# Seven normalizations moved into the blocks that use them, with changed experts, preparation, scan and output stages

## The chip, the cores and the metric

One core of a Trainium2 chip runs the whole program. The metric is the device time of one execution in microseconds, the median of several.

## The reference

Eight residual layers over `x` of 2048 tokens by 128 features, all float32. Each has the form `x = x + f(layernorm(x))`. `f` is in turn: attention with 16 heads of 8, a GELU feed-forward, attention with 16 heads of 64, a gated feed-forward, attention over three neighbours, a top-1 mixture of experts, a neural memory, and a top-2 mixture of experts.

The changed stages compute this:

```python
# top-1 experts (L2_ffn)
logits = xt @ router_w + router_b
probs = softmax(logits);  gate = max(probs);  idx = argmax(probs)
out_all = einsum('th,ehd->ted', xt, expert_w) + expert_b
y = gate * out_all[idx]

# neural memory (L3_attn), D = 32, chunks of 64 tokens
k, v, q = (causal_dwconv(hidden @ W.T, taps, bias) for each)     # 4 taps
alpha, eta, theta = means of sigmoid, sigmoid, softplus of hidden @ W.T + b
for each chunk:
    g = grad of sum((silu(k @ W1.T) @ W2.T - v) ** 2), clipped by its norm
    S = eta * S - theta * g;  W = (1 - alpha) * W + S             # per token
    out = silu(q @ W1t) @ W2t
out = rms_normalized(out @ Wo.T) * norm_g * (hidden @ gW.T + gb)
```

## The kernel before

X stays in SBUF as 16 tiles of 128 tokens by 128 features, and the eight layers run one after the other, each in one or more blocks with a barrier between blocks. Ahead of each layer a block of its own normalizes X: VectorE writes 16 normalized tiles, TensorE transposes them into PSUM, and ScalarE copies four chunks of 512 tokens into `xnT`, while the queue of SyncE loads the layer's weights. The experts stage computes all eight experts' products for each tile and adds each, times its one-hot weight, into X on VectorE. The memory layer is a preparation block (projections, convolution, and the scans that give the coefficients), a scan block of 32 chunks that depend on each other, and an output block. Within a block the engines run their own instruction streams, ordered by semaphores.

Of the kernel before, what the change touches and what calls it, by code (L numbers as in the profile page):

```python
# [9 lines left out]
U32 = mybir.dt.uint32  # L10
# [5 lines left out]
P = 128  # L16
# [174 lines left out]
def norm_semaphores(sem):  # L191

    return {n: sem(f"norm_{n}") for n in ("normed", "transposed")}


def norm_stage(nc, tag, r, s, X, xnT, ident, moments, load):

    with ExitStack() as ctx:
        sb, ps, _ = stage_memory(nc, ctx, tag)
        xn = sb("xn", [P, NT, D])
        tp = ps("tp", [P, NC, CW])
        with nc.Block() as block:  # L205
            @block.sync
            def _(sp):
                load(sp)

            @block.vector  # L210
            def _(dve):
                if r in LATE_MOMENTS:
                    for c in range(NC):
                        moments.sums(dve, c)
                    moments.roots(dve, 0, NC)
                for t in range(NT):
                    nc.vector.tensor_scalar(xn[:, t, :], X[:, t, :], moments.mv[:, t, 0:1], moments.rstd[:, t:t + 1],
                                            ALU.subtract, ALU.mult).then_inc(s["normed"], 1)

            @block.scalar  # L220
            def _(act):
                for c in range(NC):
                    act.wait_ge(s["transposed"], r * NT + TPC * (c + 1))
                    nc.scalar.activation(xnT[:, c * CW:(c + 1) * CW], tp[:, c, :], ACT.Copy)

            @block.tensor
            def _(pe):
                for t in range(NT):
                    pe.wait_ge(s["normed"], r * NT + t + 1)
                    nc.tensor.transpose(tp[:, t // TPC, (t % TPC) * P:(t % TPC + 1) * P], xn[:, t, :],  # L230
                                        ident[:, :]).then_inc(s["transposed"], 1)


# [32 lines left out]
def l0_attend(nc, ctx, W, norm, xnT, vals, ident, ones, V, QS, KS):  # L266
# [14 lines left out]
    norm(load_weights)  # L281
# [42 lines left out]
    with nc.Block() as block:  # L324
        @block.tensor
        def _(pe):
# [58 lines left out]

            pe.wait_ge(w_loaded, 16)
            pe.wait_ge(b_loaded, 32)
            for key in plan[0]:
                mx_task(key)
# [13 lines left out]
        def _(act):  # L403
            act.wait_ge(b_loaded, 32)
# [42 lines left out]
        def _(dve):  # L447
# [5 lines left out]

            for c in range(NC):
                split_low(c)
# [43 lines left out]
        def _(sp):  # L499
# [26 lines left out]

            place(0)
# [79 lines left out]
def l0_ffn(nc, W, norm, X, xnT, ones, moments):  # L607

    NB = F0 // P
    with ExitStack() as ctx:  # L610
# [13 lines left out]
        norm(load)  # L624
# [5 lines left out]
        with nc.Block() as block:  # L630
            @block.tensor
            def _(pe):
                pe.wait_ge(loaded.sem, loaded.all)
# [22 lines left out]
            def _(act):  # L656
                act.wait_ge(loaded.sem, loaded.all)
# [7 lines left out]
            def _(dve):  # L665
                dve.wait_ge(loaded.sem, loaded.all)
# [19 lines left out]
def l1_attention(nc, W, norm, X, xnT, ident, ones):  # L686
# [5 lines left out]
    with ExitStack() as ctx:  # L692
# [18 lines left out]
        norm(load)  # L711
# [337 lines left out]
def l1_ffn(nc, W, norm, X, xnT, ones, F, fs):  # L1049

    NB = F1 // P
    with ExitStack() as ctx:
# [11 lines left out]
        norm(load)  # L1064
# [8 lines left out]
        with nc.Block() as block:  # L1073
            @block.tensor
            def _(pe):
                pe.wait_ge(scaled, 2)
# [10 lines left out]
                for n in range(NC * NB):  # L1087
                    c, b = divmod(n, NB)
                    if n >= 2:
                        pe.wait_ge(h_done, n - 1)  # L1090
# [9 lines left out]
            def _(act):  # L1100
                for n in range(NC * NB):
# [21 lines left out]
            def _(dve):  # L1123
                dve.wait_ge(loaded.sem, loaded.all)
# [28 lines left out]
def l2_attention(nc, W, norm, X, xnT, ident, ones, moments):  # L1153
# [7 lines left out]
    with ExitStack() as ctx:  # L1161
# [18 lines left out]
        norm(load)  # L1180
# [38 lines left out]
        with nc.Block() as block:  # L1219
            @block.tensor  # L1220
            def _(pe):
                pe.wait_ge(loaded.sem, loaded.all)

                def project(*keys):
                    for key in keys:
                        i, c = key
                        n = slot[key]
                        if n >= 4:
                            pe.wait_ge(act_read, n - 3)
                        src = xnT if i == XP else xp  # L1230
# [74 lines left out]
            def _(act):  # L1305
                act.wait_ge(loaded.sem, loaded.all)
# [59 lines left out]
            def _(dve):  # L1366
                link = Chain(dve, dve_order)
                dve.wait_ge(loaded.sem, loaded.all)
# [96 lines left out]
def l2_ffn(nc, W, norm, X, xnT, ident, ones):  # L1465

    with ExitStack() as ctx:
# [15 lines left out]
        norm(load)  # L1483
# [3 lines left out]
        top = sb("top", [P, NT, E8])  # L1487
        index = sb("index", [P, NT, E8], U32)
        indexf = sb("indexf", [P, NT])
        mask = sb("mask", [P, NT, E8])  # L1490
        maskT = sb("maskT", [E8, NT, P])
        lg = ps("lg", [P, NT, E8])
        mt = ps("mt", [P, 2, CW])
        po = ps("po", [P, 4, CW])
        lg_full, shifted, expd, dve_order = sem("lg_full"), sem("shifted"), sem("expd"), sem("dve_order")
        mask_done, mt_full, mt_read = sem("mask_done"), sem("mt_full"), sem("mt_read")
        po_full, added, biases_full, biased = sem("po_full"), sem("added"), sem("biases_full"), sem("biased")
        topped = sem("topped")
        HALF = E8 // 2
        units = [(2 * p + j, h) for p in range(NT // 2) for h in range(2) for j in range(2)]  # L1500

        def adds_of(u):
            return E8 * (u // 2) + (E8 if u % 2 else E8 - 1)

        with nc.Block() as block:
            @block.tensor
            def _(pe):
                pe.wait_ge(loaded.sem, loaded.all)
                for t in range(NT):
                    last = nc.tensor.matmul(lg[:, t, :], xnT[:, t * P:(t + 1) * P], rw[:, :], start=True, stop=True)  # L1510
                last.then_inc(lg_full, 1)

                def experts(u):
                    t, h = units[u]
                    if u >= 4:
                        pe.wait_ge(added, adds_of(u - 4))
                    nc.tensor.matmul(po[:, u % 4, :], xnT[:, t * P:(t + 1) * P], ew[:, HALF * h:HALF * (h + 1), :],
                                     start=True, stop=True).then_inc(po_full, 1)
# [17 lines left out]
                for u in range(4):  # L1536
                    experts(u)
                pe.wait_ge(mask_done, 1)
                for u in range(4, len(units)):
                    experts(u)  # L1540
                    if u % 8 == 5:
                        turn(u // 8)
                    if u % 8 == 7:
                        biases(u // 8)

            @block.scalar
            def _(act):
                act.wait_ge(shifted, 1)
                nc.scalar.activation(e[:, :, :], e[:, :, :], ACT.Exp).then_inc(expd, 1)
                for c in range(NC):  # L1550
                    act.wait_ge(mt_full, c + 1)
                    nc.scalar.activation(maskT[:, TPC * c:TPC * (c + 1), :],
                                         mt[0:E8, 0, :].rearrange("e (t p) -> e t p", p=P), ACT.Copy).then_inc(mt_read, 1)

            @block.vector
            def _(dve):
                link = Chain(dve, dve_order)
                dve.wait_ge(loaded.sem, loaded.all)
                dve.wait_ge(lg_full, 1)

                link(nc.vector.tensor_tensor(probs[:, :, :], lg[:, :, :], rb[:, :].unsqueeze(1).broadcast_to([P, NT, E8]),
                                             ALU.add))
                link(nc.vector.tensor_reduce(rowmax[:, :], probs[:, :, :], axis=AX.X, op=ALU.max))
                wide = rowmax[:, :].unsqueeze(2).broadcast_to([P, NT, E8])
                nc.vector.tensor_tensor(e[:, :, :], probs[:, :, :], wide, ALU.subtract).then_inc(shifted, 1)
# [3 lines left out]
                link(nc.vector.tensor_tensor(probs[:, :, :], e[:, :, :], wide, ALU.mult))  # L1569
                for t in range(NT):  # L1570
                    nc.vector.max(top[:, t, :], probs[:, t, :]).then_inc(topped, 1)
                for t in range(NT):
                    dve.wait_ge(topped, t + 1)
                    nc.vector.max_index(index[:, t, :], top[:, t, :], probs[:, t, :]).then_inc(topped, 1)
                dve.wait_ge(topped, 2 * NT)
                one_hots(nc, link, probs, top, index, indexf, expert_no, mask, 0)
                nc.vector.tensor_tensor(mask[:, :, :], mask[:, :, :], top[:, :, 0:1].broadcast_to([P, NT, E8]),
                                        ALU.mult).then_inc(mask_done, 1)
                dve.wait_ge(mask_done, 1)
                adds = 0  # L1580
                for u in range(0, len(units), 2):
                    h = units[u][1]
                    dve.wait_ge(po_full, u + 2)
                    if u % 8 == 0 and u:
                        dve.wait_ge(biased, u // 8)
                    for i in range(HALF):
                        for j in range(2):
                            t = units[u + j][0]
                            if adds >= 2:
                                dve.wait_ge(added, adds - 1)  # L1590
                            nc.vector.scalar_tensor_tensor(X[:, t, :], po[:, (u + j) % 4, i * D:(i + 1) * D],
# [336 lines left out]
def l3_prepare(nc, ctx, W, norm, xnT, ident, ones, T):  # L1928
# [62 lines left out]
    with nc.Block() as block:  # L1991
        @block.tensor
        def _(pe):
# [16 lines left out]
            def gate(i):  # L2010
                b = GATE_BANK[i]
                pe.wait_ge(oma_done, 2 * (b + 1))
                if b == 0:
                    pe.wait_ge(kt_read, 2)
# [668 lines left out]
```

## Time and profile before

| what | value |
|---|---|
| time, median of 3 | 3037.89 us (3034.91 to 3043.79) |
| profiled execution, time and span | 3041.35 us, 3039.6 us |
| PE busy | 2865.2 us (94%) |
| DVE busy | 2198.7 us (72%) |
| ACT busy | 1436.9 us (47%) |
| POOL busy | 762.3 us (25%) |
| memory scan (2653.5 to 2840 us): PE busy, granted clock | 166.03 of 186.50 us, 0.50 |
| experts (2549 to 2595 us): PE, DVE, ACT busy, granted clock | 38.93, 42.21, 2.65 of 46.00 us, 0.93 |

PE is TensorE (PEld its weight loads), DVE is VectorE, ACT is ScalarE, POOL is GpSimd. The granted clock is TensorE's, as a share of full speed. A row of the timeline merges instructions of one kind that follow each other: where they start, how long they last together, and how many they are (x). What stands in brackets is the engine's idle time before them and what ended it.

### The profile page before, as it was taken

How to read it: one execution, taken by the hardware profiler on the slowest of the kernel's cores; microseconds unless marked ns; L12 is line 12 of the kernel's file. 1: busy time of each engine (PE TensorE's matmuls, PEld its weight loads, DVE VectorE, ACT ScalarE, POOL GpSimd, SP SyncE). 2: the span in 40 equal slices, each digit the busy share in tenths (PEclk: the TensorE clock that was granted, in tenths of full speed). 3: DMA queues.
4: the chain of work that ended last, by engine and by line, in shares of the span. 5: the costliest groups of instructions: out<-in, count | busy, mean ns of one | idle time of the engine just before them, and what ended most of it. 6: DMA issues, size and time to landing. Idle time of an engine off the chain costs nothing. (4 is left out here: it accounts for less than half of the span.)

```text
span 3039.6 us, 43162 instructions
## 1 busy us (share of the span) xinstructions
PE 2865.2 (94%) x15588; PEld 1781.1 (59%) x15588; DVE 2198.7 (72%) x4611; ACT 1436.9 (47%) x2774; POOL 762.3 (25%) x680
## 2 busy tenths in 40 slices
PE   6999999999976999999999999999999887799698
PEld 4666666666643555555555555555555444466587
DVE  6888888888836877777777777777776467766655
ACT  3666666666641344444444444444444330433343
POOL 1000000000000344444444444444444310066200
PEclk7999999999996899999999999999999898655599
DMA  4121212121005011111101111101110000000000
GB/s 100 28 53 27 53 27 53 27 53 22 1 10 126 1 42 42 42 42 29 35 22 42 42 42 36 35 18 39 42 42 1 33 8 8 6 2 2 18 1 15
DMA packets 45476, 96.39 MB, mean 32 GB/s; under 512 B 13440, under 2 KB 33488, under 8 KB 37072
## 3 DMA queue, kind: packets, MB, share of 16 engines
q1 hardware_dynamic: 45264, 93.63, 13.5%
q8 instruction: 124, 2.03, 0.3%
q14 instruction: 88, 0.72, 0.1%
HBM read 35.67 MB, written 7.34 MB: 14 GB/s over the span
## 5 line engine op out<-in xcount | busy, mean ns | idle before, releaser
L963 ACT ACTIVATE l1a_PT<-l1a_st 128x512 f32<-128x512 f32 x1024 | 596.6, 598 | 760.7 <-PE l1a_st L879 756.5
L980 DVE TENSOR_REDUCE l1a_m<-l1a_aux 128x1 f32<-128x512 f32 x1024 | 667.0, 685 | 125.9 <-PE l1a_aux L841 123.8
L930 POOL TENSOR_TENSOR l1a_acc<-l1a_acc,l1a_PT 128x1024 f32<-128x1024 f32 x224 | 570.2, 2546 | 680.2 <-ACT l1a_PT L963 680.2
L465 DVE TENSOR_REDUCE l0s_mquad<-l0s_mx 128x1 f32<-128x512 f32 x1024 | 635.5, 683 | 142.7 <-PE l0s_mx L350 142.7
L440 ACT ACTIVATE l0s_PT<-l0s_st 128x512 f32<-128x512 f32 x1024 | 529.1, 602 | 274.3 <-PE l0s_st L366 271.6
L892 PE MATMUL l1a_ov<-l1a_PT,l1a_V 128*64 128x512 f32 x2048 | 495.7, 605 | 0.0
L877 PE MATMUL l1a_st<-l1a_QA,l1a_KA 128*128 128x512 f32 x1024 | 447.3, 437 | 2.3 <-issue 2.3
L366 PE MATMUL l0s_st<-l_QS,l_KS 128*128 128x512 f32 x1024 | 438.5, 431 | 5.3 <-DMA l_QS<-l0s_mrow 2.7
L350 PE MATMUL l0s_mx<-l_KS,l_QS 120*128 120x512 f32 x1024 | 417.7, 414 | 7.1 <-DMA l_QS<-qk_rows 7.0
L879 PE MATMUL l1a_st<-l1a_QB,l1a_KB 65*128 65x512 f32 x1024 | 405.9, 396 | 0.0
L841 PE MATMUL l1a_aux<-l1a_KA,l1a_QA 128*128 128x512 f32 x1024 | 399.0, 438 | 0.8 <-DVE l1a_lo L992 0.8
L350 PEld LDWEIGHTS l0s_mx<-l_KS,l_QS 120*128 120x128 f32 x1024 | 328.6, 321 | 50.6 <-DVE l0s_mquad L465 10.5
L1028 DVE TENSOR_TENSOR l1a_acc<-l1a_acc,l1a_PT 128x1024 f32<-128x1024 f32 x224 | 272.6, 1217 | 90.6 <-ACT l1a_PT L963 90.6
L841 PEld LDWEIGHTS l1a_aux<-l1a_KA,l1a_QA 128*128 128x128 f32 x1024 | 200.9, 196 | 176.9 <-DVE l1a_m L980 82.0
L381 PE MATMUL l0s_ov<-l0s_PT,l_V 128*32 128x256 f32 x4096 | 274.1, 385 | 0.0
L892 PEld LDWEIGHTS l1a_ov<-l1a_PT,l1a_V 128*64 128x64 f32 x2048 | 124.2, 136 | 239.4 <-issue 178.3
L366 PEld LDWEIGHTS l0s_st<-l_QS,l_KS 128*128 128x128 f32 x1024 | 196.2, 192 | 116.5 <-ACT l0s_PT L440 86.0
L877 PEld LDWEIGHTS l1a_st<-l1a_QA,l1a_KA 128*128 128x128 f32 x1024 | 194.0, 189 | 109.3 <-issue 62.3
L919 POOL MEMSET l1a_KB<- 1x4096 f32 x1 | 3.5, 3504 | 901.4 <-POOLq L205 901.4
L879 PEld LDWEIGHTS l1a_st<-l1a_QB,l1a_KB 65*128 65x128 f32 x1024 | 193.7, 189 | 47.6 <-issue 13.5
L381 PEld LDWEIGHTS l0s_ov<-l0s_PT,l_V 128*32 128x32 f32 x4096 | 106.8, 109 | 103.8 <-issue 50.9
L1015 DVE SCALAR_TENSOR_TENSOR top_X<-l1a_aux,l1a_rinv,top_X 128x128 f32<-128x128 f32 x256 | 71.8, 344 | 54.8 <-PE l1a_aux L864 54.8
(349 smaller groups left out, 2642.4 us busy)
## 6 DMA issues: line engine op xcount, KB each, us to landing
l1a_KA<-l1a_hi SPq DMA_DIRECT2D x32, 512.0 KB, 8.2
l_KS<-qk_rows SPq DMA_DIRECT2D x64, 192.0 KB
l_QS<-qk_rows SPq DMA_DIRECT2D x128, 96.0 KB
l1a_QA<-l1a_hi SPq DMA_DIRECT2D x16, 512.0 KB, 4.5
l1a_QA<-l1a_lo SPq DMA_DIRECT2D x16, 512.0 KB, 8.6
l1a_QB<-l1a_hi SPq DMA_DIRECT2D x16, 512.0 KB, 4.5
l1a_KB<-l1a_lo SPq DMA_DIRECT2D x16, 512.0 KB, 6.4
qk_rows<-l0s_hi SPq DMA_DIRECT2D x64, 64.0 KB, 5.3
```

Source lines behind the costliest of these rows:

```text
L350: last = nc.tensor.matmul(o, q[:, tile, :], KS[r, h % BUF0, c * CW:(c + 1) * CW], start=True, stop=True)
L366: nc.tensor.matmul(st[:, b % ST0, :], KS[:, h % BUF0, kt * P:(kt + 1) * P], QS[:, h % BUF0, q:q + CW], start=True, stop=True).then_inc(st_ ...
L381: last = nc.tensor.matmul(ov[32 * q:32 * (q + 1), u % 2, :], V[:, u // 2, 2 * n + e, :], PT[:, (2 * r + e) % PT0, q // 2, at], start=(n == ...
L440: nc.scalar.activation(PT[:, g % PT0, b % 2, :], st[:, b % ST0, :], ACT.Exp).then_inc(exp_done, 1)
L465: nc.vector.tensor_reduce(mquad[:, u % 2, tile, g:g + 1], mx[:, n % MX0, :], axis=AX.X, op=ALU.max).then_inc(mx_free[n % MX0], 1)
L841: last = nc.tensor.matmul(o, QA[:, h % 3, q * P:(q + 1) * P], KA[:, h % 3, c * CW:(c + 1) * CW], start=True, stop=True)
L877: nc.tensor.matmul(st[:, u % ST1, :], KA[:, h % 3, kt * P:(kt + 1) * P], QA[:, h % 3, qc * CW:(qc + 1) * CW], start=True, stop=False)
L879: last = nc.tensor.matmul(st[:, u % ST1, :], KB[:, h % 2, kt * P:(kt + 1) * P], QB[:, h % 2, qc * CW:(qc + 1) * CW], start=False, stop=True)
L892: last = nc.tensor.matmul(ov[HD1 * (qc % 2):HD1 * (qc % 2) + HD1, qc // 2, :], V[:, h // 2 % 2, kt, HD1 * (h % 2):HD1 * (h % 2) + HD1], PT ...
L930: nc.gpsimd.tensor_tensor(acc[:, h % 2, 1, :], first, PT[:, g % PT_SLOTS, :], ALU.add).then_inc(added_pool, 1)
L963: nc.scalar.activation(PT[:, g % PT_SLOTS, (u % 2) * CW:(u % 2 + 1) * CW], st[:, u % ST1, :], ACT.Exp, scale=1.0 / float(np.sqrt(HD1))).th ...
L980: nc.vector.tensor_reduce(m4[:, b, q, c:c + 1], src, axis=AX.X, op=ALU.max).then_inc(aux_read, 1)
```

## The change

The block of its own is kept for one of the eight normalizations (before the second attention). For the other seven, the normalization's instructions stand at the head of each engine's stream in the stage's own block, the transposes use PSUM banks that the stage fills later, and a semaphore per chunk tells TensorE that `xnT` is ready.

```diff
+class Norm:
+    def vector(self, dve, xn):
...
+        for t in range(NT):
+            nc.vector.tensor_scalar(xn[:, t, :], self.X[:, t, :], moments.mv[:, t, 0:1], moments.rstd[:, t:t + 1],
+                                    ALU.subtract, ALU.mult).then_inc(self.s["normed"], 1)
+        dve.wait_ge(self.s["normed"], (self.r + 1) * NT)
+    def scalar(self, act, tp):
+        for c in range(NC):
+            act.wait_ge(self.s["transposed"], self.r * NT + TPC * (c + 1))
+            self.nc.scalar.activation(self.xnT[:, c * CW:(c + 1) * CW], tp[:, c, :], ACT.Copy
+                                      ).then_inc(self.s["copied"], 1)
+    def ready(self, engine, c):
+        engine.wait_ge(self.s["copied"], self.r * NC + c + 1)
...
             @block.tensor
             def _(pe):
+                norm.tensor(pe, xn, dn)
                 pe.wait_ge(scaled, 2)
...
+                    if b == 0:
+                        norm.ready(pe, c)
```

Experts: the argmax is found by whole-tile operations in place of `max` and `max_index`; experts 4 to 7 are scaled on ScalarE into `part`, and VectorE adds these in 512-wide adds.

```diff
-                for t in range(NT):
-                    nc.vector.max(top[:, t, :], probs[:, t, :]).then_inc(topped, 1)
-                for t in range(NT):
-                    dve.wait_ge(topped, t + 1)
-                    nc.vector.max_index(index[:, t, :], top[:, t, :], probs[:, t, :]).then_inc(topped, 1)
+                link(nc.vector.tensor_reduce(rowmax[:, :], probs[:, :, :], axis=AX.X, op=ALU.max))
+                link(nc.vector.tensor_tensor(e[:, :, :], probs[:, :, :], over_experts(rowmax[:, :]), ALU.is_lt))
+                link(nc.vector.scalar_tensor_tensor(e[:, :, :], e[:, :, :], float(E8), over_tokens(expert_no[:, :]),
+                                                    op0=ALU.mult, op1=ALU.add))
+                link(nc.vector.tensor_reduce(first[:, :], e[:, :, :], axis=AX.X, op=ALU.min))
...
+                    for i in range(HALF):
+                        nc.scalar.activation(part[:, c % 2, i, t % TPC, :], pa[:, t % 2, i * D:(i + 1) * D], ACT.Copy,
+                                             scale=mask[:, t, HALF + i:HALF + i + 1]).then_inc(scaled, 1)
...
+                        for i in range(HALF):
+                            if i:
+                                dve.wait_ge(summed, HALF * c + i)
+                            nc.vector.tensor_tensor(x, x, tiles(part[:, c % 2, i, :, :]), ALU.add).then_inc(summed, 1)
```

Preparation: the four taps are multiplied into the projection weights, and TensorE accumulates four shifted products; the rate sums stand earlier; `abs` goes to ScalarE, the split of q and v to VectorE, the squares of k from GpSimd to ScalarE.

```diff
+            def convolve(c):
+                pe.wait_ge(taps_done, 1)
+                pe.wait_ge(eta_done, 2 * (c + 1))
+                nc.tensor.matmul(pb[0:R3, c, :], wt[:, TAPS - 1, :], xnT[:, cols(c)], start=True, stop=False)
+                for back in range(1, TAPS):
+                    skip = back if c == 0 else 0
+                    op = nc.tensor.matmul(pb[0:R3, c, skip:CW], wt[:, TAPS - 1 - back, :],
+                                          xnT[:, c * CW + skip - back:(c + 1) * CW - back], start=False,
+                                          stop=back == TAPS - 1)
+                op.then_inc(conv_full, 1)
...
-            def conv(c):
-                dve.wait_ge(raw_done, c + 1)
-                dve.wait_ge(y_done, c + 1)
-                y = T["k"][:, cols(c)]
-                for j in range(TAPS - 1):
-                    op = nc.vector.scalar_tensor_tensor(y, raw[:, j + c * CW:j + (c + 1) * CW], cw[:, j:j + 1], y,
-                                                        op0=ALU.mult, op1=ALU.add)
```

Scan: the last of the three `y1` matmuls stands behind `pred`, the transpose `htok` behind `dh`, the second activation ahead of `dz`; ScalarE takes `rest` and `ckq` from GpSimd, whose remaining operations are in another order.

```diff
                     nc.tensor.matmul(pred, state[:, c % 4, 1, 0, :], hd[:, c % 3, :], start=True, stop=True
                                      ).then_inc(s["pred_full"], 1)
                     if c >= 1:
-                        pe.wait_ge(s["tok_done"], 3 * c)
-                    if c >= 2:
-                        pe.wait_ge(s["m2_ready"], c - 1)
-                    nc.tensor.transpose(htok, hd[:, c % 3, :], ident[0:DM, 0:DM]).then_inc(s["htok_full"], 1)
+                        second_half_y1(c - 1)
                     pe.wait_ge(s["dp_ready"], c + 1)
...
                     nc.tensor.matmul(dh, W2[:, c % 2, :], dp[:, :], start=True, stop=True).then_inc(s["dh_full"], 1)
                     if c >= 1:
-                        pe.wait_ge(s["second_coef"], c)
+                        pe.wait_ge(s["tok_done"], 3 * c)
+                    if c >= 2:
+                        pe.wait_ge(s["m2_ready"], c - 1)
+                    nc.tensor.transpose(htok, hd[:, c % 3, :], ident[0:DM, 0:DM]).then_inc(s["htok_full"], 1)
                     nc.tensor.transpose(tp, dp[:, :], ident[0:DM, 0:DM])
...
                     nc.vector.tensor_tensor(state[:, c % 4, :, 1, :], base[:, 2, :, :],
                                             both_e.rearrange("p (l d) -> p l d", l=2), ALU.add).then_inc(s["ends_done"], 1)
+                    second_activation(c - 1)
...
-                if c >= 1:
-                    second_activation(c - 1)
```

Output: the product with the gate comes before the reciprocal root, and the scaling by it and the addition to X are one operation.

```diff
-                        link.open(nc.vector.scalar_tensor_tensor(o[:, t, :], po[:, c, (t % TPC) * D:(t % TPC + 1) * D],
-                                                                 inv[:, t:t + 1], T["gate"][:, t, :],
-                                                                 op0=ALU.mult, op1=ALU.mult))
...
-                    nc.vector.tensor_tensor(xt, xt, ot, ALU.add).then_inc(added, 1)
+                        nc.vector.scalar_tensor_tensor(X[:, t, :], o[:, t, :], inv[:, t:t + 1], X[:, t, :],
+                                                       op0=ALU.mult, op1=ALU.add).then_inc(added, 1)
```

## Rows read from the trace of the kernel before

**Rows 1.** Timeline, seam into the gated feed-forward: start us, us, engine, line, operation, [idle<-releaser].

```profile
2425.34 0.60 ACT L224 ACTIVATE top_xnT<-n_tp 128x512 f32<-128x512 f32 x1 [0.43 <-PE n_tp L230]
...
2427.11 8.31 PE L1092 MATMUL l1f_gu<-top_xnT,l1f_w 128*128 128x512 f32 x12 [1.81 <-DVE l1f_w L1126]
```

**Rows 2.** Timeline of DVE: bias adds of the third attention, and the experts stage.

```profile
2477.06 2.49 DVE L81 TENSOR_TENSOR top_X<-top_X,l2a_bo 128x512 f32<-128x512 f32 x4
...
2552.09 1.19 DVE L1571 MAX8 l2f_top<-l2f_probs 128x8 f32<-128x8 f32 x16
...
2567.27 8.36 DVE L1591 SCALAR_TENSOR_TENSOR top_X<-l2f_po,l2f_mask,top_X 128x128 f32<-128x128 f32 x32
```

**Rows 3.** Timeline: preparation (DVE), then one chunk of the scan (PEld).

```profile
2611.79 2.31 DVE L2155 SCALAR_TENSOR_TENSOR l3a_k<-l3p_raw,l3p_cw,l3a_k 96x512 f32<-96x512 f32 x3 [2.88 <-ACT l3a_k L2074]
...
2653.11 0.35 DVE L2214 TENSOR_SCALAR l3a_theta<-l3p_pp 64x16 f32<-64x16 f32 x2 [5.11 <-PE l3p_pp L2056]
...
2722.06 0.17 PEld L2307 LDWEIGHTS l3s_bank<-l3s_hd,l3a_state 32*32 32x32 f32 x2 [0.17 <-DVE l3s_hd L2458]
```

More of the change, by code:

```diff
@@ new lines, in norm_semaphores, with __init__, tensor, stage @@
+    return {n: sem(f"norm_{n}") for n in ("normed", "transposed", "copied")}
+class Norm:
+    def __init__(self, nc, tag, r, s, X, xnT, ident, moments):
+        self.nc, self.tag, self.r, self.s = nc, tag, r, s
+        self.X, self.xnT, self.ident, self.moments = X, xnT, ident, moments
+    def vector(self, dve, xn):
+        nc, moments = self.nc, self.moments
+        if self.r in LATE_MOMENTS:
+            for c in range(NC):
+                moments.sums(dve, c)
+            moments.roots(dve, 0, NC)
+        for t in range(NT):
[3 more added lines that the diff above has]
+    def scalar(self, act, tp):
+        for c in range(NC):
+            act.wait_ge(self.s["transposed"], self.r * NT + TPC * (c + 1))
+            self.nc.scalar.activation(self.xnT[:, c * CW:(c + 1) * CW], tp[:, c, :], ACT.Copy
+                                      ).then_inc(self.s["copied"], 1)
+    def tensor(self, pe, xn, tp):
+        for t in range(NT):
+            pe.wait_ge(self.s["normed"], self.r * NT + t + 1)
+            self.nc.tensor.transpose(tp[:, t // TPC, (t % TPC) * P:(t % TPC + 1) * P], xn[:, t, :],
+                                     self.ident[:, :]).then_inc(self.s["transposed"], 1)
+    def ready(self, engine, c):
+        engine.wait_ge(self.s["copied"], self.r * NC + c + 1)
+    def stage(self, load):
+        with ExitStack() as ctx:
+            sb, ps, _ = stage_memory(self.nc, ctx, self.tag)
+            xn = sb("xn", [P, NT, D])
+            tp = ps("tp", [P, NC, CW])
+            with self.nc.Block() as block:
+                @block.sync
+                def _(sp):
+                    load(sp)
+                @block.vector
+                def _(dve):
+                    self.vector(dve, xn)
+                @block.scalar
+                def _(act):
+                    self.scalar(act, tp)
+                @block.tensor
+                def _(pe):
+                    self.tensor(pe, xn, tp)
@@ L384, in values @@
                 last.then_inc(pv_done, 1)
+            norm.tensor(pe, xn, mx)
             pe.wait_ge(w_loaded, 16)
             pe.wait_ge(b_loaded, 32)
-            for key in plan[0]:
+            for i, key in enumerate(plan[0]):
+                if i < MX0:
+                    norm.ready(pe, i)
                 mx_task(key)
@@ L709, in load @@
                 sp.dma_start(Wo[HD1 * half:HD1 * (half + 1), :, :], W["L1_attn_Wo"]).then_inc(small_in, 16)
-        norm(load)
+        norm.stage(load)
         hi = sb("hi", [P, S], F32R)
@@ L1579, in _ @@
                 dve.wait_ge(mask_done, 1)
                 adds = 0
[L1581 to L1585, printed above, removed]
+                for t in range(0, NT, 2):
+                    dve.wait_ge(pv_full, t + 2)
                     for i in range(HALF):
                         for j in range(2):
-                            t = units[u + j][0]
@@ L1703, in block_before, with _ @@
             return max([i for i in range(d) if downs[i][1] == c], default=None)
+        tp = ab.rearrange("p i j w -> p (i j) w")
         with nc.Block() as block:
+            @block.sync
+            def _(sp):
+                load(sp)
             @block.tensor
             def _(pe):
+                norm.tensor(pe, xn, tp)
+                norm.ready(pe, NC - 1)
                 pe.wait_ge(loaded.sem, loaded.all)
@@ L1946, in l3_prepare @@
     ksq = sb("ksq", [CHUNK, NCH, DM])
-    loaded = W["loads"].stage(12)
+    loaded = W["loads"].stage(13)
     def load(sp):
@@ L2035, in key_query, with rate @@
                 last.then_inc(kq_full, 1)
+            def rate():
+                pe.wait_ge(ln_done, 1)
+                pe.wait_ge(gate_read, 2)
+                for n in range(NT):
+                    last = nc.tensor.matmul(pp[:, 1, n:n + 1], soft[MAIN, n * P:(n + 1) * P], lead[MAIN, 1:2],
+                                            start=True, stop=True)
+                last.then_inc(th_full, 1)
             project(0)
             project(1)
-            sums(0)
+            eta_sum(0)
+            keep_sum(0)
             project(2)
-            sums(1)
+            eta_sum(1)
+            keep_sum(1)
+            convolve(0)
             project(3)
-            sums(2)
-            sums(3)
-            pe.wait_ge(gain_done, 2)
+            eta_sum(2)
+            keep_sum(2)
+            convolve(1)
+            eta_sum(3)
+            keep_sum(3)
             gate(0)
+            key_query(0)
+            convolve(2)
             gate(1)
-            turn()
-            for c in range(NC):
-                key_query(c)
-            gate(2)
-            gate(3)
-            pe.wait_ge(ln_done, 1)
-            pe.wait_ge(gate_read, 1)
-            for n in range(NT):
-                last = nc.tensor.matmul(pp[:, 1, n:n + 1], soft[MAIN, n * P:(n + 1) * P], lead[MAIN, 1:2],
-                                        start=True, stop=True)
-            last.then_inc(th_full, 1)
+            rate()
+            convolve(3)
+            key_query(1)
+            gate(2)
+            key_query(2)
+            gate(3)
+            turn()
+            key_query(3)
         @block.scalar
         def _(act):
+            norm.scalar(act, pb)
             act.wait_ge(loaded.sem, loaded.all)
@@ L2100, in _ @@
             act.wait_ge(d1_set, 1)
             eta_of(0)
-            project(2)
+            gates(2)
             eta_of(1)
-            project(3)
+            convolved(0)
+            gates(3)
             eta_of(2)
+            act.wait_ge(tanh_done, NC)
+            nc.scalar.activation(tn[low, :], tn[low, :], ACT.Abs).then_inc(abs_done, 1)
+            convolved(1)
             eta_of(3)
-            for c in range(NC - 1):
-                query(c)
+            act.wait_ge(half_set, 1)
@@ L2109, in _ @@
+            act.wait_ge(abs_done, 1)
+            nc.scalar.activation(soft[3 * DM:4 * DM, :], tn[low, :], ACT.Ln, scale=0.5, bias=half[low, :]).then_inc(ln_done, 1)
             move(0)
-            for c in range(NC - 1):
-                value(c)
-            query(NC - 1)
-            act.wait_ge(half_set, 1)
-            act.wait_ge(abs_done, NC)
-            nc.scalar.activation(soft[3 * DM:4 * DM, :], tn[low, :], ACT.Ln, scale=0.5, bias=half[low, :]).then_inc(ln_done, 1)
-            nc.scalar.activation(gate_half[:, :], cw[:, 0:1], ACT.Tanh)
+            convolved(2)
```

386 lines of the change are left out of this document (211 added, 175 removed).

## The prediction

> Most of the span lies in the two large attentions, whose loops stay as they are. The change acts in a chain of short stages, each waiting for the one before, so time taken out of a stage's own chain comes out whole.
>
> Seams. The last copy of the normalized tile ends at 2425.94 us, the stage's first matmul follows at 2427.11 [rows 1]; with the barrier gone and chunk 0 ready before, I take 1.3 us for each of five seams, 6.5 us. The other two (experts, last feed-forward) wait for their weights' landing, which doesn't move: nothing.
>
> Experts. Maxima (1.19 us [rows 2]) and index searches (over 2 us) become four operations of about 0.3 us: 2.3 us. VectorE then spends 8.36 us on 32 multiply-adds [rows 2]. Half of the 128 go to ScalarE, for 16 wide adds at 0.62 us (four take 2.49 us [rows 2]): 16.7 us less, 10 us more, and 1.5 us of waits: 8 us. TensorE's 32 products at some 0.86 us come close to the new length.
>
> Preparation. The convolution, 2.31 us a chunk on VectorE, goes to TensorE, which pays about 14 us for it; the wait of 5.11 us for the rate sums goes away as they move forward [rows 3]. TensorE becomes the limit; I take 6 us.
>
> Scan. The weight load for pred starts 0.17 us late, behind a matmul that now follows it [rows 3]: at most 5 us in 32 chunks. The earlier activation and later transpose may give half back: 3 us. Output: 1 us.
>
> Sum: 6.5 + 10.3 + 6 + 3 + 1 = 27 us, from 3037.9 to 3011 us. The strongest way to slower: transpose and activation, moved, delay the scan's chain by 0.6 us a chunk, 19 us, and TensorE's convolution runs at half clock, 28 us, against gains of 17 us elsewhere: 3068 us.
>
> I predict 3011 us, range 2999 to 3023; faster 0.94, within 0.3% 0.04, slower 0.02.

## The result and the profile after

The kernel after takes 3025.37 us (median of 5, 3021.58 to 3025.59), the kernel before 3037.89 us. The ratio is 0.9951, with a 95% interval from 0.9938 to 0.9965: 12.5 us less, where 27 us were forecast.

The page of the kernel after: the busy share of each engine, and the granted clock in the 40 slices of the span, in tenths.

```profile
PE 2859.4 (95%) x15612; PEld 1773.7 (59%) x15612; DVE 2178.5 (72%) x4512; ACT 1473.1 (49%) x2893; POOL 744.9 (25%) x614
...
PEclk7999999999997899999999999999999988855599
```

The three slices at 5 are the scan, at half the clock as before. The busy times hardly tell the two kernels apart: TensorE lost 5.8 us, VectorE 20.2, GpSimd 17.4, and ScalarE took up 36.2 us. So the two traces are cut at one event that both have, the first normalized tile of each stage on VectorE, and the stretches between are compared. (The profiled executions took 3041.35 and 3023.19 us. Before's is 3.5 us over its median and after's 2.2 us under its own, so the stretches sum to 18.2 us and not to 12.5.) The traces of the kernel after and of five experiments that share its code show how far a stretch scatters: row two of the table is 857.5 to 859.7 us long in them, the first feed-forward 39.0 to 40.0, the third attention 64.3 to 64.5. Row one is 14.9 to 15.9 us, in the five that leave it as it is. So neither row two nor the first feed-forward shows a change.

| stretch, us | before | after | change |
|---|---|---|---|
| first attention, first normalized tile to first split | 9.62 | 14.85 | +5.2 |
| from there to the first feed-forward | 859.39 | 857.73 | -1.7 |
| first feed-forward | 39.65 | 38.99 | -0.7 |
| second attention | 1500.03 | 1500.02 | 0.0 |
| gated feed-forward | 50.56 | 48.17 | -2.4 |
| third attention | 65.61 | 64.37 | -1.2 |
| experts | 64.26 | 58.71 | -5.6 |
| preparation | 52.77 | 52.14 | -0.6 |
| scan and output | 206.18 | 194.87 | -11.3 |
| last feed-forward | 179.65 | 179.69 | 0.0 |

The seam into the gated feed-forward of the kernel after, in the timeline (columns as in [rows 1], which it answers):

```profile
2428.15 0.35 DVE L1165 TENSOR_SCALAR l1f_w<-l1f_wi 128x384 f32<-128x384 int32 x1
2428.21 0.60 ACT L216 ACTIVATE top_xnT<-l1f_dn 128x512 f32<-128x512 f32 x1 [0.43 <-PE l1f_dn L222]
2428.56 2.07 PE L1129 MATMUL l1f_gu<-top_xnT,l1f_w 128*128 128x512 f32 x2 [0.39 <-DVE l1f_w L1165]
```

TensorE starts 0.25 us before the last copy ends, where it started 1.17 us behind it. In both kernels its wait ends with VectorE's scaling of the weights (L1126 before, L1165 after). Before, the scaling stood behind the barrier, and so behind all four copies; now it stands right behind the tiles.

VectorE in the experts stage of the kernel after, in the timeline; it answers the last two rows of [rows 2]:

```profile
2551.37 0.29 DVE L1651 SCALAR_TENSOR_TENSOR l2f_e<-l2f_e,l2f_expert_no 128x128 f32<-128x128 f32 x1
...
2553.79 4.23 DVE L1666 SCALAR_TENSOR_TENSOR top_X<-l2f_pv,l2f_mask,top_X 128x128 f32<-128x128 f32 x16 [1.16 <-PE l2f_pv L1582]
2559.69 2.87 DVE L1678 TENSOR_TENSOR top_X<-top_X,l2f_part 128x512 f32<-128x512 f32 x4 [1.67 <-ACT l2f_part L1628]
2562.59 0.69 DVE L1681 TENSOR_TENSOR top_X<-l2f_mt,top_X 128x512 f32<-128x512 f32 x1
2563.20 4.22 DVE L1666 SCALAR_TENSOR_TENSOR top_X<-l2f_pv,l2f_mask,top_X 128x128 f32<-128x128 f32 x16
2568.41 2.87 DVE L1678 TENSOR_TENSOR top_X<-top_X,l2f_part 128x512 f32<-128x512 f32 x4 [1.00 <-ACT l2f_part L1628]
```

The searches have become four operations of 0.29 us, one of them L1651, and behind them VectorE now waits 1.16 us for TensorE's product. A group of four token tiles takes 8.73 us (2559.69 to 2568.41), of which VectorE works 2.87 + 0.69 + 4.22 = 7.78 us and waits 1.00 us for ScalarE. In the kernel before, VectorE worked through the same group without a wait, in 9.24 us (from 2567.27 in [rows 2] to 2576.51):

```profile
2576.51 8.36 DVE L1591 SCALAR_TENSOR_TENSOR top_X<-l2f_po,l2f_mask,top_X 128x128 f32<-128x128 f32 x32
```

What ScalarE waits for in turn is seen on TensorE in the same stage of the kernel after, in the timeline, and in the busy time of the engines in one window (its columns: length, then busy time and instructions of PE, PEld, DVE, ACT and POOL, then granted clock, DMA share, GB/s):

```profile
2567.92 1.15 PE L1597 MATMUL l2f_mt<-l2f_eb,l2f_maskT 8*128 8x128 f32 x8
2569.00 1.12 PE L1576 MATMUL l2f_pa<-l2f_ew,top_xnT 128*128 128x512 f32 x2
```

```profile
2548.00:2589.00 41.00, 36.74 (x114) 17.61 (x114) 33.97 (x97) 20.17 (x69) 0.10 (x3) 0.92 0.00 0
```

TensorE is busy for 36.74 of 41.00 us, at a clock of 0.92, and from one group's start to the next (2560.27 to 2569.00) it has no gap: in its middle groups the experts stage is now TensorE's.

### The profile page after: what moved, and what is told of

Same layout as the page of the kernel before. It is cut to its first block and busy times, and to the rows that moved or that the text cites. A ratio compares the mean times of both kernels' runs of the same rounds, so it can differ in the third digit from the quotient of the medians.

```text
span 3021.4 us, 43107 instructions
## 1 busy us (share of the span) xinstructions
PE 2859.4 (95%) x15612; PEld 1773.7 (59%) x15612; DVE 2178.5 (72%) x4512; ACT 1473.1 (49%) x2893; POOL 744.9 (25%) x614
```

## The first seam: what held the gain back

The start of the kernel before, VectorE and GpSimd, in the timeline of each:

```profile
11.88 4.19 DVE L217 TENSOR_SCALAR n_xn<-top_X,top_mv,top_rstd 128x128 f32<-128x128 f32 x16 [0.54 <-PEq L92]
21.50 1.23 DVE L451 TENSOR_TENSOR l0s_lo<-l0s_full,l0s_hi 128x1024 fp32r<-128x1024 f32 x1 [5.43 <-ACT l0s_hi L423]
...
17.42 6.92 POOL L494 MEMSET l_V<- 128x8192 f32 x1 [10.74 <-POOLq L205]
```

The same of the kernel after, in the timeline:

```profile
11.82 6.92 POOL L515 MEMSET l_V<- 128x8192 f32 x1 [5.13 <-POOLq L92]
11.86 10.72 DVE L209 TENSOR_SCALAR l0s_xn<-top_X,top_mv,top_rstd 128x128 f32<-128x128 f32 x16 [0.54 <-PEq L92]
...
26.71 1.22 DVE L471 TENSOR_TENSOR l0s_lo<-l0s_full,l0s_hi 128x1024 fp32r<-128x1024 f32 x1 [4.12 <-ACT l0s_hi L443]
```

And VectorE's normalized tiles by themselves, in the kernel after: the shortest, the median and the longest, in ns.

```profile
L209 DVE TENSOR_SCALAR l0s_xn<-top_X,top_mv,top_rstd x16: 330/344/6960, 11.9 to 22.2; 128x128 f32<-128x128 f32 x16
```

The tiles take 10.72 us and not 4.19. The first takes 6.96 us. The second starts 0.26 us behind it and ends 0.07 us behind it, so its record shows 6.77 us; the third and fourth take 0.64 and 0.46 us, and the other twelve about 0.34 us as before. GpSimd's clearing of V lasts 6.92 us and starts 0.04 us ahead of the first tile. Before, the end of the normalization's own block kept GpSimd from starting it until 17.42 us, when the tiles were done. It ran beside VectorE's first split then, and that split (1.23 us) wasn't longer than now without it (1.22 us). The experiment `memset_held` below tests it.

## The experiments

### memset_held: the clearing of V waits for the normalized tiles

One wait is added to GpSimd's stream; all the rest is the kernel after.

```diff
         @block.gpsimd
         def _(pool):
+            pool.wait_ge(norm.s["normed"], (norm.r + 1) * NT)
             nc.gpsimd.memset(V[:, :, :, :], 0.0).then_inc(v_set, 1)
```

> GpSimd's zeroing of V waits until VectorE has written its 16 normalized tiles. Theory, VectorE shut out by GpSimd: with the whole change the 16 tiles take 10.72 us, one instruction of them 6.96 us, as long as GpSimd's memset of 6.92 us that starts 0.04 us earlier; held back, the 16 take 4.2 us again, the first split on VectorE moves from 26.71 us to about 20.2, and the kernel gains about 6.5 us on the whole change, some 3019 us. Rival, the missing barrier itself (cold instruction streams, the weights' loads starting at the same time) delays VectorE: the 16 tiles stay near 10 us and the time stays at 3025 us.

Measured: 3017.34 us (median of 5, 3015.13 to 3019.54), ratio 0.9922 (0.9909 to 0.9936) to the kernel before on the same chip (3041.19 us). Its timeline:

```profile
11.70 4.19 DVE L209 TENSOR_SCALAR l0s_xn<-top_X,top_mv,top_rstd 128x128 f32<-128x128 f32 x16 [0.54 <-PEq L92]
20.01 1.23 DVE L471 TENSOR_TENSOR l0s_lo<-l0s_full,l0s_hi 128x1024 fp32r<-128x1024 f32 x1 [4.12 <-ACT l0s_hi L443]
...
15.95 6.93 POOL L516 MEMSET l_V<- 128x8192 f32 x1 [9.26 <-DVE l0s_xn L209]
```

The tiles are back at 4.19 us, and the first split follows the first tile by 8.31 us, against 14.85 us after and 9.62 us before. So the clearing beside the tiles costs 6.5 us in this stretch, and without it the seam brings 1.3 us, the price that the forecast gave one seam. The median lies 8.0 us under that of the kernel after, whose ratio to before was 0.9951 (0.9938 to 0.9965); in the two traces the spans differ by 3.6 us only, as row two of the table and the first feed-forward are 1.1 and 1.0 us longer here, within their scatter. The rival, that VectorE is slow because the barrier is gone, fell: the barrier is still gone here, and the tiles take 4.19 us.

### stages_back: the seven normalizations in blocks of their own again

The seven stages get their own block for the normalization back; the changed experts, preparation, scan and output stay.

```diff
-        xn = sb("xn", [P, NT, D])
+        norm.stage(load)
...
-                norm.tensor(pe, xn, dn)
...
-                    norm.ready(pe, c)
...
-                norm.vector(dve, xn)
```

> All seven normalizations get their block and barriers back; experts, preparation, scan and output stay changed. Theory, the seams' gains and the loss at the first one cancel: the first tile of the first attention to its first split goes from 14.85 back to 9.6 us, the other six stretches each lose 0.5 to 1.5 us, 5 to 6 us in all, and the kernel stays within 1.5 us of the whole change, near 3025 us. Rival, the six other seams gave nothing and only the first one counts: the kernel gains 5 us, near 3020 us.

Measured: 3022.94 us (median of 4, 3021.7 to 3024.19), ratio 0.9952 (0.9935 to 0.9969), against 0.9951 with the normalizations moved. Stretch by stretch, the move costs 5.2 us at the first split (9.67 us here) and brings 2.5 us in the gated feed-forward and 1.3 in the third attention. Row two (858.98 us here) and the first feed-forward (39.85 us) lie within the scatter of the kernels with the move. The experts take 58.80 us here too, and the last feed-forward 179.6 us: TensorE waits for a load in both. In the preparation the move costs 1.3 us: 50.83 us here, 52.14 us with it. The median lies between the theory's 3025 us and the rival's 3020 us; the ratios, each to the kernel before in its own series, and the spans, which are 0.6 us apart, speak for the theory: gains and losses of the seams cancel. But the first seam isn't the only loss.

That last one looks like the first seam once more, in small. The preparation of the kernel after, VectorE, GpSimd and then TensorE, in the timeline:

```profile
2597.77 2.77 DVE L209 TENSOR_SCALAR l3p_xn<-top_X,top_mv,top_rstd 128x128 f32<-128x128 f32 x4
...
2597.72 1.96 POOL L2247 COPY l3p_d<-l3p_delta 128x2048 f32<-128x2048 f32 x1 [8.53 <-DMA l3a_W<-in_L_attn_mW]
...
2600.86 2.97 PE L2094 MATMUL l3p_pp<-top_xnT,l3p_wp 128*96 128x512 f32 x4
```

The same stage of `stages_back`, in the timeline:

```profile
2595.45 4.19 DVE L209 TENSOR_SCALAR n_xn<-top_X,top_mv,top_rstd 128x128 f32<-128x128 f32 x16
...
2601.59 1.98 DVE L2204 TENSOR_TENSOR l3p_gW<-l3p_gW,l3p_ng 128x128 f32<-128x128 f32 x1
2603.49 0.28 DVE L2205 TENSOR_TENSOR l3p_gb<-l3p_gb,l3p_ng 128x128 f32<-128x128 f32 x1
...
2601.32 2.11 POOL L2196 COPY l3p_d<-l3p_delta 128x2048 f32<-128x2048 f32 x1
```

With the move, four tiles beside the copy of 1.96 us take 2.77 us, and the 16 tiles 5.84 us in place of 4.19. Without it the tiles are alone, and it is L2204 that is caught, at 1.98 us where its twin L2205 takes 0.28 us; nothing waits for that. The stopped tile also leaves TensorE without work for 1.43 us in the middle of its transposes, and its first four projections (L2094) take 2.97 us, where in `stages_back` they take 1.93 us: the granted clock from there to 2610 us is 0.89 with the move and 1.00 without it. No run holds this copy back alone, so the parts of the 1.3 us aren't measured one by one.

### scan_order_old: the scan's old order on TensorE and VectorE

TensorE's and VectorE's streams of the scan are those of before; ScalarE's and GpSimd's are the new ones.

```diff
-                    if c == NCH:
-                        second_half_y1(o)
+                    nc.tensor.matmul(y1, dwe[:, o % 4, 0, :], ckq[:, o % 2, :], start=False, stop=True
+                                     ).then_inc(s["y1_full"], 1)
...
                     if c >= 1:
-                        second_half_y1(c - 1)
+                        pe.wait_ge(s["tok_done"], 3 * c)
+                    if c >= 2:
+                        pe.wait_ge(s["m2_ready"], c - 1)
+                    nc.tensor.transpose(htok, hd[:, c % 3, :], ident[0:DM, 0:DM]).then_inc(s["htok_full"], 1)
...
-                    second_activation(c - 1)
...
+                if c >= 1:
+                    second_activation(c - 1)
```

> In the scan only the order of TensorE's and VectorE's instructions is put back; ScalarE still does rest and ckq, GpSimd still has less work in the new order. Theory, two parts add up: the order is worth about 0.16 us a chunk at pred less 0.07 later, so a chunk goes from 5.18 to about 5.27 us and the kernel loses 3 us; the r operations on VectorE stay at 0.15 us. Rival, the order is worth all of it: a chunk takes 5.5 us again and the kernel loses 10 to 11 us.

Measured: 3028.55 us (median of 4), ratio 0.9958 (0.9943 to 0.9973). Scan and output take 197.91 us, 3.0 us more than after; a chunk takes 5.30 us (median) where it takes 5.18 after and 5.52 before. In the traces of five kernels with the new scan, this stretch is 194.9 to 195.0 us, so the 3.0 us stand clear of the scatter there, while the times alone (0.9958 and 0.9951) don't part the kernels. So the order is worth 3 us, as the forecast had it for the whole scan, and the rival, that it is worth all of the gain, fell.

### scan_split_old: the scan's old work on ScalarE and GpSimd

The reverse: ScalarE's and GpSimd's streams are those of before (`rest` and `ckq` on GpSimd, its operations in the old order), TensorE's and VectorE's are new.

```diff
+                    link(nc.gpsimd.tensor_scalar(rest[:, :], e1[:, :], -0.25, 0.25, ALU.mult, ALU.add))
...
-                    query_factor(c, 0)
...
+                    nc.gpsimd.tensor_scalar(base[:, 2, :, :], now[:, :, 1, :], T["E"][0:DM, end(c)], 1.0,
+                                            ALU.mult, ALU.mult).then_inc(s["base_e"], 1)
...
+                    nc.gpsimd.tensor_scalar(ckq[:, c % 2, :], T["CKQ"][:, at(c)], thU[:, c:c + 1], 1.0,
+                                            ALU.mult, ALU.mult).then_inc(s["ckq_done"], 1)
```

> In the scan only ScalarE's and GpSimd's work is put back (rest, ckq and both qa on GpSimd in the old order); TensorE and VectorE keep the new order. Theory, GpSimd slows VectorE: GpSimd works again during the root chain, the operations L2606 and L2610 go from 0.15 to about 0.25 us, a chunk from 5.18 to about 5.43 us, and the kernel loses 7 to 9 us. Rival, only the order counts: a chunk stays at 5.2 us and the time within 1 us of the whole change.

Measured: 3027.16 us (median of 4, 3026.05 to 3033.99), ratio 0.9956 (0.9941 to 0.9971). Scan and output take 200.12 us, 5.2 us more than after, and a chunk takes 5.33 us (median). The trace is of the slowest of the four executions, 6.8 us over the median: its preparation, whose code is that of the kernel after, takes 54.90 us, at a granted clock of 0.53 from 2606 to 2616 us. The scan runs at 0.50 in every trace, so its 5.2 us aren't of that kind; the median is 1.8 us over that of the kernel after, which the intervals of the ratios don't part from 5.2. Much of it is in VectorE's chain for the reciprocal root, one-column operations on 64 partitions. Here they are in the kernel before, by tile (shortest, median, longest in ns):

```profile
L2489 DVE SCALAR_TENSOR_TENSOR l3s_r<-l3s_r,l3s_gn x32: 210/280/344, 2658.0 to 2829.5; 64x1 f32<-64x1 f32 x32
L2490 DVE SCALAR_TENSOR_TENSOR l3s_r<-l3s_r x32: 241/252/253, 2658.3 to 2829.9; 64x1 f32<-64x1 f32 x32
...
L2494 DVE SCALAR_TENSOR_TENSOR l3s_r<-l3s_r x32: 151/242/253, 2658.5 to 2830.1; 64x1 f32<-64x1 f32 x32
```

In the kernel after:

```profile
L2605 DVE SCALAR_TENSOR_TENSOR l3s_r<-l3s_r,l3s_gn x32: 209/210/213, 2650.9 to 2812.8; 64x1 f32<-64x1 f32 x32
L2606 DVE SCALAR_TENSOR_TENSOR l3s_r<-l3s_r x32: 150/150/219, 2651.2 to 2813.1; 64x1 f32<-64x1 f32 x32
...
L2610 DVE SCALAR_TENSOR_TENSOR l3s_r<-l3s_r x32: 151/152/252, 2651.4 to 2813.2; 64x1 f32<-64x1 f32 x32
```

And in `scan_split_old`:

```profile
L2596 DVE SCALAR_TENSOR_TENSOR l3s_r<-l3s_r x32: 152/166/244, 2656.2 to 2823.1; 64x1 f32<-64x1 f32 x32
...
L2600 DVE SCALAR_TENSOR_TENSOR l3s_r<-l3s_r x32: 151/244/244, 2656.5 to 2823.4; 64x1 f32<-64x1 f32 x32
```

What goes on beside them shows in one chunk of the kernel before, VectorE and then GpSimd, in the timeline:

```profile
2713.58 0.34 DVE L2489 SCALAR_TENSOR_TENSOR l3s_r<-l3s_r,l3s_gn 64x1 f32<-64x1 f32 x1
2713.96 0.24 DVE L2490 SCALAR_TENSOR_TENSOR l3s_r<-l3s_r 64x1 f32<-64x1 f32 x1
...
2713.60 0.31 POOL L2415 TENSOR_TENSOR l3s_qa<-l3a_q,l3a_A 32x64 f32<-32x64 f32 x1
2713.88 0.31 POOL L2415 TENSOR_TENSOR l3s_qa<-l3a_q,l3a_C 32x64 f32<-32x64 f32 x1
```

In the kernel after GpSimd idles through that chain, between these two rows of its timeline:

```profile
2712.58 0.31 POOL L2527 TENSOR_TENSOR l3s_base<-l3s_base 32x64 f32<-32x64 f32 x1
2714.38 0.31 POOL L2534 TENSOR_TENSOR l3s_h2a<-l3s_h,l3a_A 32x64 f32<-32x64 f32 x1 [1.49 <-PE l3s_bank L2449]
```

The new split is worth 5.2 us with the new order, less than the 7 to 9 that the theory gave. One of the root's operations is slow again (244 ns against 152) and one by a little (166 against 150), not three. These two make 0.11 of the 0.15 us by which a chunk is longer; the rest isn't traced to an operation, and as `rest` and `ckq` change engine in the same edit, no run moves GpSimd's work alone. Nor is every operation beside GpSimd slow: the one between the two (L2598) takes 0.14 us in each of these kernels. The stretch of 11.3 us divides at the last chunk's root: 9.8 us come before it, and 1.5 us behind it, in the end of the scan and the output stage (30.4 us before, 28.9 after, 28.9 and 29.0 in the two experiments). Of the 9.8 us, the experiments give 3.0 and 5.2; 1.6 us come only with both together.

### one_tap: the convolution with only its last tap

This kernel leaves out three of the four taps, 24 of TensorE's 512-wide matmuls, so it computes another convolution.

```diff
-                nc.tensor.matmul(pb[0:R3, c, :], wt[:, TAPS - 1, :], xnT[:, cols(c)], start=True, stop=False)
-                for back in range(1, TAPS):
...
+                nc.tensor.matmul(pb[0:R3, c, :], wt[:, TAPS - 1, :], xnT[:, cols(c)], start=True, stop=True
+                                 ).then_inc(conv_full, 1)
```

> The preparation's convolution leaves out three of its four taps (the time steps behind), so 24 of TensorE's 512-wide matmuls are gone; its values are those of one tap. Theory, TensorE sets the length of the preparation: the 24 matmuls stood for 2.7 to 3.4 us in each of four chunks, and the stretch from the first normalized tile to the scan goes from 52.1 to 40 to 42 us. Rival, ScalarE's and VectorE's own chain sets it: the stretch shortens by less than 4 us.

Measured: 3025.54 us (one run). With less work the preparation takes 53.12 us, and not less than 52.14. That TensorE alone sets the length is refuted; the rival, VectorE's and ScalarE's chain, holds for the part up to the rate sums, but doesn't give a longer stage. A window of the kernel after (columns as above), and its TensorE in the timeline:

```profile
2630.00:2640.00 10.00, 10.00 (x44) 6.17 (x43) 3.55 (x9) 1.94 (x3) 0.00 (x0) 0.81 0.00 0
```

```profile
2625.24 5.42 PE L2147 MATMUL l3p_pp<-l3p_lead,l3p_soft 64*128 64x1 f32 x32 [0.88 <-DVE l3a_gate L2280]
2630.59 2.02 PE L2109 MATMUL l3p_pb<-top_xnT,l3p_wt 128*96 128x512 f32 x2
2632.41 3.42 PE L2112 MATMUL l3p_pb<-top_xnT,l3p_wt 128*96 128x512 f32 x6
2635.75 1.15 PE L2139 MATMUL l3p_pb<-l3a_q,l3a_k 32*128 32x128 f32 x8
```

The same window of `one_tap`:

```profile
2630.00:2640.00 10.00, 10.00 (x36) 7.75 (x37) 3.08 (x8) 1.94 (x3) 0.00 (x0) 0.50 0.01 2
```

And its TensorE in the timeline:

```profile
2624.68 6.96 PE L2142 MATMUL l3p_pp<-l3p_lead,l3p_soft 64*128 64x1 f32 x32 [6.83 <-DVE l3a_gate L2275]
...
2633.52 2.07 PE L2134 MATMUL l3p_pb<-l3a_q,l3a_k 32*128 32x128 f32 x8
```

TensorE idles 6.83 us until VectorE has added the second part of the gate (L2275, L2280 in the kernel after), which the rate sums stand behind. They start 28.8 us into the stage, where they start 30.5 us into it in the kernel after: VectorE lets them come only 1.7 us earlier. Then TensorE makes the rate sums, one column wide, and its granted clock is at 0.50, the lower of its two levels (1.2 GHz of 2.4): eight key products take 2.07 us, where they take 1.15 us in the kernel after. So most of the time of the missing matmuls became a wait for VectorE, and what was left of it went to a slower clock.

### rates_later: the rate sums behind the last convolution

TensorE's rate sums stand behind the last convolution and key product, and VectorE's reading of them likewise.

```diff
             gate(1)
-            rate()
             convolve(3)
             key_query(1)
+            rate()
             gate(2)
...
+            apart(3)
+            key_query(1)
             dve.wait_ge(th_full, 1)
...
-            apart(3)
-            key_query(1)
```

> In the preparation TensorE's rate sums stand behind the last convolution and the key-query products of chunk 1, and VectorE reads them there. TensorE has one gap of 0.88 us between its first matmul and the end of its work in the preparation (42 us). Theory, order and clock still hold some of it: the last convolution no longer follows sums of one column, at which the clock falls (its first two matmuls 2.02 us where they take 1.10 us elsewhere), and the gap is filled; the stretch goes from 52.1 to 49 to 50.5 us. Rival, TensorE's work alone sets it, in any order: 51.3 to 52.1 us. Second rival, the table load of 1.28 us and the copies at the end set it: no change.

Measured: 3025.41 us (median of 5, 3024.35 to 3027.41), ratio 0.9959 (0.9945 to 0.9973); the preparation takes 53.20 us, which none of the three theories gave. TensorE in its timeline:

```profile
2629.43 1.15 PE L2139 MATMUL l3p_pb<-l3a_q,l3a_k 32*128 32x128 f32 x8
2630.51 5.60 PE L2147 MATMUL l3p_pp<-l3p_lead,l3p_soft 64*128 64x1 f32 x32
2636.04 2.08 PE L2122 MATMUL l3p_pp<-l3p_gW,top_xnT 128*128 128x128 f32 x8
```

The last convolution gets its full clock (its first two matmuls take 1.02 us, 2.02 in the kernel after), and the groups behind the rate sums lose it: 2.08 us for eight matmuls that took 1.15 us just before. In the kernel after, the convolution of 2.02 + 3.42 us follows the rate sums, and the groups behind it are at 1.15 us again. In all three kernels, what comes right behind the rate sums starts at half clock. Idling ahead of them isn't needed for it: here TensorE has no gap there, and it stays at half clock up to the end of its work, as with one tap. What differs in the kernel after is what follows the sums: eight wide matmuls, where here come eight small ones, and with one tap two wide ones and then small ones.

VectorE's wait in the preparation of the kernel after, in the timeline; it answers the second row of [rows 3]:

```profile
2630.70 0.36 DVE L2307 TENSOR_SCALAR l3a_theta<-l3p_pp 64x16 f32<-64x16 f32 x2 [4.71 <-PE l3p_pp L2147]
2636.57 0.41 DVE L2275 TENSOR_SCALAR l3a_q<-l3a_k 32x512 f32<-32x512 f32 x1 [5.52 <-ACT l3a_k L2201]
```

The wait of 5.11 us is now 4.71 us, and behind it stands one of 5.52 us for the last convolution, on TensorE since the change.

## Why the prediction was wrong in its size, and what moved the time

The change made the kernel faster by 12.5 us (3037.89 to 3025.37 us), where 27 us were forecast, and the time lies outside the range of 2999 to 3023 us. What made it faster: the neural memory's scan with its output (11.3 us less in the trace) and the experts (5.6 us). What held it back most, and what the forecast missed, is one instruction of GpSimd at the start. Moving the first normalization into the attention's own block took away the barrier that had kept GpSimd's clearing of V, 6.92 us on 128 x 8192 elements, from the normalization. It now starts with the tiles, and VectorE's first tile stands still for it: 6.96 us, where a tile takes 0.34 us by itself. With one wait added that holds the clearing back until the tiles are done, and nothing else, the kernel took 3017.34 us (ratio 0.9922, 0.9909 to 0.9936, where the change alone has 0.9951), and the first stretch fell from 14.85 to 8.31 us.

The Trainium skill, SBUF — State Buffer, section "Who interferes with whom", says that VectorE and GpSimd share one pair of ports as an exclusive lock for the whole instruction, that a `tensor_scalar` can take both pairs, and that who comes second blocks fully. The trace agrees: the clearing leads by 0.04 us, and the first tile, a `tensor_scalar`, lasts 6.96 us and ends 0.08 us behind the clearing.

- *Five seams (moved normalizations) at 1.3 us each, 6.5 us; two seams nothing.* This is the step that failed most. The price of one seam was right where it could be read: the third attention gained 1.2 us, the gated feed-forward 2.4, and the first attention 1.3 us once the clearing waited. In the first feed-forward nothing shows: 39.65 us before, and 39.0 to 40.0 us in six traces with the normalization moved. The two seams said to bring nothing were also met: experts and last feed-forward take the same with the normalization out or in (58.80 and 58.71 us, 179.6 and 179.7 us). But with all seven put back and the rest of the change kept, the kernel took 3022.94 us, ratio 0.9952 (0.9935 to 0.9969), against 0.9951, and in the traces the span is 0.6 us shorter with them put back: the seams together brought nothing that can be measured. The first lost 5.2 us at its first split. The preparation lost 1.3 us where a gain of 1.3 was forecast: a GpSimd copy of 1.96 us now starts beside its tiles, which take 5.84 us and not 4.19, and TensorE's first four projections behind them take 2.97 us and not 1.93, at a lower granted clock. That the copy is the cause of it all wasn't tested alone. The forecast asked what TensorE no longer waited for, and not what else the barrier had been keeping apart.
- *Experts 10.3 us: 2.3 for the mask and 8 for the additions.* 5.6 us came. The mask's operations on VectorE did become 2.3 us shorter, but behind them it now waits 1.16 us for TensorE's product. The additions were mis-sized, 3.7 us and not 8: VectorE's own work fell from 9.24 us to 7.78 us per four token tiles, and the period only to 8.73 us, so they brought 0.5 us in each of the two middle groups (1.5 in the first and 1.2 in the last), not 2. Four wide additions take 2.87 us, 0.72 apart where the forecast took 0.62 from four bias additions in 2.49 us; one alone lasts 0.69 and 0.68 us, but in the new code each waits for the one before. Above all the period became TensorE's: eight products at 0.86 us, 0.60 us for turning the mask and 1.15 us for the biases make 8.6 us. The remaining 0.6 us of the 5.6 lie ahead of the mask. The forecast had seen that the products "come close to the new length", and left out of the sum the other two, which stand on the same engine.
- *Preparation 6 us, as the convolution leaves VectorE and the wait of 5.11 us for the rate sums goes away.* With the normalization in its own block the stage gained 1.9 us, with it moved 0.6 us. The wait didn't go away: it is 4.71 us, and one of 5.52 us for TensorE's last convolution stands behind it. TensorE became the limit only from the rate sums on; up to them VectorE is as close, and TensorE waits 0.88 us for it there. With three of the four taps left out, 24 wide matmuls less, the stage took 53.12 us, not under 52.14 us: TensorE waited 6.83 us for VectorE's gate, the rate sums started only 1.7 us earlier in the stage, and behind them the granted clock was 0.50 and not 0.81, and the key products took 2.07 us and not 1.15. With the rate sums put behind the last convolution, the stage took 53.20 us: the half clock then fell on the products instead. So the step that failed here is the overlap: one engine's wait was taken off the sum, while the next wait stood right behind it.
- *Scan 3 us and output 1 us.* 11.3 us came, 9.8 of them up to the last chunk's reciprocal root and 1.5 behind it, in the end of the scan and the output; this step missed on the low side, in the scan. The order of TensorE and VectorE, on which the 3 us rested, is worth 3.0 us: with the old order alone put back the stretch grew by that. Nothing had been set down for the work that left GpSimd, which seemed to be off the path. With ScalarE and GpSimd alone put back to their old work, the stretch grew by 5.2 us in the one trace. Two of the root's one-column operations on VectorE had medians of 252 and 242 ns before, where GpSimd works beside them, and have 150 and 152 ns now that GpSimd idles through that chain (2712.89 to 2714.38 us in one chunk). With the old work back, they were at 166 and 244 ns, which is 0.11 of the 0.15 us that a chunk grew by. The last 1.6 us of the scan's gain come only with both together. The change came out nearer to its forecast by this miss, which is luck: it made up for almost half of the other three.
- *The way to slower, 3068 us, by a moved transpose and activation that delay the scan, and a convolution at half clock.* It didn't come: a chunk of the scan went from 5.52 to 5.18 us. The half clock did touch the last convolution (2.02 and 3.42 us for its first two and other six matmuls, which take 1.02 and 2.74 us at full clock), for 1.7 us and not 28.

In the trace's own difference the misses are 7.1 us in the seams, 4.7 in the experts and 4.1 in the preparation, against 7.3 us more than forecast in scan and output: 27 us become 18. The other 5.7 us, down to 12.5, belong to no stretch: the profiled execution of the kernel before took 3.5 us more than its median, and that of the kernel after 2.2 us less.

## What to carry to other kernels

A barrier between two stages also keeps their side work apart. Before you take it away, list what every idle engine will now start at once, GpSimd's large clears and copies first, and hold those behind VectorE's critical operations with one wait. Where a chain of tiny VectorE operations sets the pace, look at what GpSimd does in those microseconds, even if nothing waits for it. When a wait goes away, look for the one that stood just behind it. When work moves to an engine, add up all that this engine has in the period before you take the other's saving.

## What the hardware showed that was not expected

- A GpSimd instruction can stop a VectorE instruction for its whole length, without any semaphore between them. Beside the clearing of 6.92 us, which only writes, a `tensor_scalar` on 128 x 128 took 6.96 us (0.34 us alone), and beside a copy of 2.11 us a `tensor_tensor` on 128 x 128 took 1.98 us (0.28 us alone). But the same clearing left a `tensor_tensor` on 128 x 1024 at 1.23 us, as without it. The Trainium skill, SBUF — State Buffer, section "Who interferes with whom", has a rule that fits the last two: a VectorE instruction with two inputs in SBUF contends with a GpSimd instruction that reads SBUF, and not with one that only writes it. The first is the case of the lock, told above.
- It seems to show in small operations too: a `scalar_tensor_tensor` on 64 x 1 takes 0.15 us while GpSimd idles and often about 0.25 us beside GpSimd's operations of 0.31 us; not each one, as another of the same chain takes 0.14 us in both cases. 0.1 us in each of 32 chunks is 3 us.
- Less work on TensorE didn't make it done sooner. After 6.83 us of idling and 32 one-column products, with two wide matmuls behind them, the granted clock was 0.50 for the rest of the preparation, and eight small products took 2.07 us. With no idling ahead of the same 32 products, and small ones behind them, eight took 2.08 us too. Where eight wide matmuls followed the 32, after 0.88 us of idling, the clock from 2630 to 2640 us was 0.81, and the small ones behind took 1.15 us.
